# Another order of SyncE's transfers, and half of a tile's constants made by GpSimd

## The chip, the cores and the metric

The program runs on the eight cores of one Trainium2 chip. Each core takes two of the sixteen batch elements and runs the same instructions; no core waits for another. The time is the device time of the slowest core, in microseconds. A core has five engines with an instruction queue each: TensorE (matmul; its weight loads are listed apart), VectorE, ScalarE, GpSimd and SyncE, which here only issues transfers. All data transfers are issued from SyncE's queue, one after the other, and run on sixteen DMA engines, which also fetch the engines' code. The granted clock is the share of 2.4 GHz that TensorE was given; it has two levels, 1.0 and 0.5 (2.4 and 1.2 GHz).

## What is computed

A transformer block with adaptive layer norm, for x of 16 x 512 x 256 in f32:

```python
mod = (silu(c) @ wmod).reshape(B, 6, 1, 256)
sa, ca, ga, sb, cb, gb = ...            # shifts, scales, gates; |gate| is at least 0.25
h = layernorm(x) * (1 + ca) + sa
x = x + ga * attn(h)
h = layernorm(x) * (1 + cb) + sb
return x + gb * ffn(h)

def attn(x):                            # 16 heads of 16, chunks of 64 tokens
    q, k, v = rmsnorm(x @ Wq), rmsnorm(x @ Wk), rmsnorm(x @ Wv)
    gt = log_sigmoid(x @ Wgt) / 16      # log decay of each head and token
    bc = cumsum(gt within a chunk)
    A = (q k^T / 4) * where(j <= i, exp(bc_i - bc_j), 0)
    o = A v + exp(bc) q S               # S: state carried from chunk to chunk
    return (silu(x @ Wg) * rmsnorm(o)) @ Wo

def ffn(x):                             # xr, xk: mixes of x and its shift by one token
    return sigmoid(xr @ Wr.T) * (relu(xk @ Wk.T)**2 @ Wv.T)
```

## The kernel before

Both elements (e = 0, 1) of a core go through all stages together. `stage_orders()` writes out, by hand, in which order each engine issues its stages; an engine takes its stages strictly in that order and waits on semaphores, so a stage that waits holds everything behind it on its queue.

**The start.** SyncE issues the loads of x, the weights and `wmod`. The four projection weights land in `w_staged`, which is the first half (`q_flat[1][:, 0:4]`) of the second element's `q_masked`; ScalarE and VectorE split each weight into a rounded part and a rest, and the semaphore `w_rest` counts the rests. GpSimd makes the constant tiles with a row of selects. TensorE then does the projections of both elements: decay logits, queries, keys, values, gates.

**q_masked.** A chunk's scores of eight heads are one matmul against `q_masked[e]`, which holds the queries of each head on that head's own rows and zeros elsewhere. The zeros come by DMA from a zero tile (L469, 2 MB for an element), the queries by eight DMAs an element (`queries`, L484) out of `qT`. VectorE's `query_decays(e)` (L1310) overwrites `qT`'s first half in place and so waits for `q_placed[e]`.

**arg_rhs.** The decay exponents of one unit (eight heads, two chunks) are the product of `arg_lhs[e]` and `arg_rhs` (L990), with the mask inside. `arg_rhs` has 16 heads x 512 columns in bf16. Its constant rows are `mask_rhs` plus a column of `head_bias`, one addition for each head on ScalarE (`arg_constants`, L629), spread over ScalarE's list; heads 8 to 15 come late there, six of them around the first exponents. Six of its rows hold the decays' three bf16 parts for the two elements; SyncE copies them from `split[e]` (`query_rows`, L500), three DMAs for each element and each half of the heads. `exponents(e, u)` on TensorE waits, at the first unit of a half, for that half's six copies:

```python
            def exponents(e, u):
                half, t = unit(u)
                if t == 0:
                    pe.wait_ge(rhs_placed[half], 16 * len(PART_ROWS) * B)
```

**The loop.** Units u = 0 to 7 (half u // 4, token tile u % 4) of both elements alternate on TensorE: exponents (L990), scores (L1005), cross (state times decayed query, L1029), attend (L1039). ScalarE takes the exponential (L741), VectorE multiplies it with the scores (L1335). Between the first exponents and the first scores stands the gates' product `raw_gates` (L897); behind scores of unit 4 the first head constants `head_eps` (L1054). Before the loop TensorE has the key transposes (L945), decay products (L961), chunk products (L973, `chunk_products`) and the second modulation (L845).

**SyncE's list before.** After the first zeroing: `queries(1)` (which waits for the four rests, zeroes all of `q_flat[1]` and waits for that), the first half's query rows of element 0, `queries(0)`, the first half's rows of element 1, the second half's rows of both, then `attention_out`, which loads x once more into `x1[e]` (L492; `x1` lies where `wmod` was, so it waits for the gates' product), and at the end the stores. VectorE's `add_input` (L1354) reads `x1` behind the loop.

Of the kernel before, what the change touches and what calls it, by code (L numbers as in the profile page):

```python
# [45 lines left out]
def stage_orders():  # L46

    return dict(
        sync=[
            ("queries", 1), (("query_rows", 0), 0), ("queries", 0), (("query_rows", 0), 1), (("query_rows", 1), 0),  # L50
            (("query_rows", 1), 1), (("attention_out", 0), 0), (("attention_out", 0), 1), ("ffn_out", 0), ("ffn_out", 1)],
        gpsimd=[
            ("query_decays", 0), ("query_decays", 1), ("gated_outputs", 0), (("split_weights", 0), 0),
            (("split_weights", 1), 0), ("gated_outputs", 1), (("split_weights", 2), 0), ("token_shift", 0),
# [6 lines left out]
            ("queries", 0), ("keys", 0), ("decay_logits", 1), ("queries", 1), ("keys", 1), (("value_copies", 0), 0),  # L61
            (("value_copies", 0), 1), (("arg_constants", 8), 0), (("arg_constants", 9), 0), (("value_copies", 1), 1),
            ("silu_table", 0), (("value_copies", 1), 0), ("gates", 0), ("gates", 1), ("exp_table", 0), ("key_tails", 0),
            ("key_tokens", 0), ("scale_logs", 0), ("query_eps", 0), ("key_scale", 0), ("key_tails", 1), ("key_tokens",
            1), ("scale_logs", 1), ("key_scale", 1), ("decay_products", 0), (("arg_constants", 10), 0),
            ("decay_products", 1), (("exponents", 0), 0), (("arg_constants", 11), 0), (("arg_constants", 12), 0),
            (("arg_constants", 13), 0), (("exponents", 0), 1), (("arg_constants", 14), 0), (("exponents", 1), 0),
            (("arg_constants", 15), 0), (("exponents", 1), 1), ("raw_gates", 0), (("exponents", 2), 0), ("query_eps",
            1), (("exponents", 2), 1), (("exponents", 3), 0), (("exponents", 3), 1), (("exponents", 4), 0),
# [57 lines left out]
def adaln_block(nc, x, Wq, Wk, Wv, Wg, Wgt, Wo, WrT, WkT, WvT, mu_r, mu_k, cT, wmod, out):  # L127
# [15 lines left out]
    with ExitStack() as ctx:  # L143
# [11 lines left out]
        def sem(name):  # L155
            return ctx.enter_context(nc.semaphore(name))
# [128 lines left out]
        q_zeroed = sems("q_zeroed")  # L285
        rhs_const = sem("arg_rhs_constants")
        keep_ready = sem("chunk_keep_ready")
        sq_ready = sems("query_squares")
# [18 lines left out]
        lhs_ready = sems("lhs_ready")  # L307
        rhs_placed = [sem(f"rhs_placed_half{h}") for h in range(2)]
        projected = sems("projected")
# [135 lines left out]
        def _(sp):  # L445
# [26 lines left out]
            sp.wait_ge(vec_const, VEC_CONSTANTS)  # L472
            zero_by_dma(q_flat[0], q_zeroed[0])

            def queries(e):

                if e == B - 1:
                    sp.wait_ge(w_rest, 4)
                    zero_by_dma(q_flat[1], q_zeroed[1])
                sp.wait_ge(q_zeroed[e], 16)  # L480
                sp.wait_ge(qT_ready[e], 1)
                for h in range(HPH):
                    rows = slice(DH * h, DH * (h + 1))
                    sp.dma_start(q_masked[e][rows, :, h % GROUP, :], qT[e][rows]).then_inc(q_placed[e], 16)  # L484

            def attention_out(e, k):
                if k:
                    return

                sp.wait_ge(mod_product, 2)  # L490
                sp.wait_ge(gate_product, 1)
                sp.dma_start(x1[e], x_tiles[e]).then_inc(x_loaded[e], 16)  # L492

            def query_rows(e, half):

                sp.wait_ge(rhs_const, HPH * (half + 1))
                sp.wait_ge(split_step[e], SPLIT_DONE)
                heads = slice(half * HPH, (half + 1) * HPH)
                for r, row in zip(PART_ROWS, QUERY_ROWS[e]):
                    sp.dma_start(arg_rhs[row:row + 1, heads, :],  # L500
                                 split[e][r + heads.start:r + heads.stop, :]).then_inc(rhs_placed[half], 16)

# [12 lines left out]
        def _(pool):  # L515
# [81 lines left out]
            def ffn_out(e):  # L597

                if e < B - 1:
                    for n, tiles in enumerate(OUT_TILES[e]):  # L600
                        pool.wait_ge(ffn_ready[e], n + 1)
                        add_residual(g, e, tiles)

            walk("gpsimd", dict(gated_outputs=gated_outputs, split_weights=split_weights,
                      query_decays=query_decays,
# [3 lines left out]
        def _(act):  # L609
# [112 lines left out]
            def decay_products(e):  # L722
                act.wait_ge(e_ready[e], 2)
                if e:
                    act.wait_ge(q_zeroed[0], 16)
                    act.wait_ge(q_zeroed[1], 16)
                a.activation(decay_T[e], banks(e, 2), ACT.Exp, scale=1.0 / GATE_NORM).then_inc(decayT_step[e], 1)
# [80 lines left out]
        def _(pe):  # L808
# [170 lines left out]
            def exponents(e, u):  # L979
                half, t = unit(u)  # L980
                if t == 0:
                    pe.wait_ge(rhs_placed[half], 16 * len(PART_ROWS) * B)
                if u == 0:
# [147 lines left out]
        def _(dve):  # L1131
# [217 lines left out]
            def add_input(e, pair):  # L1349

                dve.wait_ge(attn_ready[e], pair + 1)
                dve.wait_ge(x_loaded[e], 32)
                part = x1[e][:, 2 * pair:2 * pair + 2, :].rearrange("p t d -> p (t d)")
                v.tensor_tensor(part, bank(e, pair), part, ALU.add).then_inc(x1_ready[e], 1)  # L1354
# [93 lines left out]
```

## Time and profile before

| | |
|---|---|
| median of the runs shown | 142.28 us (142.19 to 142.37, 2 runs) |
| the profiled execution's own time | 141.94 us |
| its span on the slowest core (core 4) | 140.4 us |
| spans of the eight cores | 135.2 to 140.4 us |
| busy on core 4: TensorE, VectorE, ScalarE, GpSimd | 121.9, 89.0, 79.7, 28.9 us |
| mean granted clock, core by core | 0.908 to 0.956 |

The span runs from a core's first to its last instruction; the own time has 1.54 us around it. All views below are of core 4, the slowest, unless a core is named. Times in a row are microseconds from the span's start; a row of a timeline merges neighbours of one kind (x8) and ends in brackets with the engine's idle time before it and what ended that. "issue" stands for time in which an engine waited for nothing that the profile shows. The queues of the DMA view are q1 for data and q8 and q14 for code.

### The profile page before, as it was taken

What the parts mean: (1) busy time and instruction counts of PE and PEld (TensorE: products, weight loads), DVE (VectorE), ACT (ScalarE), POOL (GpSimd) and SP (SyncE); (2) the same over time, 40 slices, a digit from 0 to 9 for tenths busy, and PEclk for the clock granted to TensorE, in tenths of its full rate; (3) what the DMA queues carried; (4) which work ended last, traced back from release to release, by engine and by line L of the source; (5) the groups of instructions that cost most, each with busy time, mean ns of one, the idle gap of its engine ahead of it and who ended that gap; (6) DMA issues with size and microseconds to landing.
All of it is one profiled execution on the core that took longest, in us unless ns stands there. A gap on an engine that the chain in (4) does not pass through costs nothing.

```text
span 140.4 us, 4356 instructions; the slowest of 8 cores (135.2 to 140.4 us)
## 1 busy us (share of the span) xinstructions
PE 121.9 (87%) x1589; PEld 80.3 (57%) x1591; DVE 89.0 (63%) x192; ACT 79.7 (57%) x149; POOL 28.9 (21%) x57
## 2 busy tenths in 40 slices
PE   0997799999995799399999299999989799999990
PEld 0364578889983558233555143545577464767980
DVE  5577954599389276575355514325738589899673
ACT  4757788994696879174754113587240623828500
POOL 5655500000000003300000000078980020110070
PEclk9999779999999659559999955999999999999997
DMA  1999999504945434100009000000000000000026
GB/s 22 200 284 259 312 323 378 183 0 139 307 151 80 77 60 78 33 0 0 12 15 296 8 5 0 5 5 5 0 0 5 0 2 0 0 0 0 7 74 225
DMA packets 10661, 12.46 MB, mean 89 GB/s; under 512 B 1840, under 2 KB 7568, under 8 KB 10640
## 3 DMA queue, kind: packets, MB, share of 16 engines
q1 hardware_dynamic: 10640, 12.18, 31.0%
q8 instruction: 13, 0.21, 0.6%
q14 instruction: 8, 0.07, 0.1%
HBM read 5.79 MB, written 1.05 MB: 49 GB/s over the span
## 4 chain that ended last, share of the span: by engine, by line
PE 45%; DMA 13%; SPq 13%; DVE 11%; issue 9%; ACT 5%; DVEq 1%; ACTq 0%
SPq L484 8%; PE ps L1069 8%; PE ps L1005 7%; DMA q_masked<-chunk_decay 6%; DMA x_buf<-in_L_attn_x 6%; PE ps L1029 5%; PE ps L1039 4%; PE ps L990 4%; PE ps L1059 3%; PE ps L1080 3%; PE ps L897 3%; SPq L500 2%; PE ps L829 2%; PE ps L1108 2%; PE ps L1054 2%
## 5 line engine op out<-in xcount | busy, mean ns | idle before, releaser
L1335 DVE TENSOR_TENSOR x_buf<-ps,x_buf 128x512 f32<-128x512 f32 x16 | 11.1, 691 | 20.2 <-PE ps L1005 20.2
L741 ACT ACTIVATE x_buf<-ps,kv_scale_log 128x512 f32<-128x512 f32 x16 | 11.0, 685 | 17.9 <-PE ps L990 17.9
L815 PE MATMUL ps<-chunk_keep 128*128 128x512 bf16 x34 | 10.6, 472 | 3.5 <-DVE chunk_keep L1145 3.5
L1005 PE MATMUL ps<-q_masked,k_buf 64*64 64x256 f32 x128 | 11.1, 418 | 0.0
L629 ACT ACTIVATE arg_rhs<-mask_rhs,head_bias 128x512 bf16<-128x512 bf16 x16 | 10.8, 709 | 0.0
L591 POOL TENSOR_TENSOR h_buf<-late,h_buf 128x512 f32<-128x512 f32 x2 | 2.5, 1268 | 39.1 <-ACT chunk_decay L730 39.1
L990 PE MATMUL ps<-arg_rhs,arg_lhs 128*64 128x512 bf16 x32 | 7.2, 446 | 2.4 <-DMA arg_rhs<-split 2.4
L815 PEld LDWEIGHTS ps<-chunk_keep 128*128 128x128 bf16 x35 | 4.0, 115 | 9.1 <-issue 7.0
L572 POOL TENSOR_TENSOR w_o_gated<-w_o,gate 128x512 f32<-128x512 f32 x1 | 1.3, 1274 | 33.9 <-ACT gate L678 33.9
L1039 PE MATMUL ps<-x_buf,v_pairs 64*32 64x64 f32 x512 | 7.7, 233 | 0.0
L1039 PEld LDWEIGHTS ps<-x_buf,v_pairs 64*32 64x32 f32 x512 | 5.0, 112 | 4.7 <-issue 4.7
L1108 PE MATMUL ps<-q_masked,w_fk 128*128 128x512 f32 x16 | 7.2, 592 | 0.0
L760 ACT ACTIVATE rstd<-ln_mv,eps_ln 128x4 f32<-128x4 f32 x2 | 0.6, 298 | 10.3 <-DVE ln_mv L1178 10.3
L1378 DVE SCALAR_TENSOR_TENSOR q_masked<-q_masked,mu,k_buf 128x512 f32<-128x512 f32 x8 | 6.3, 825 | 0.2 <-DVE q_masked L415 0.2
L945 PE MATMUL ps<-ident,k_buf 128*128 128x128 f32 x16 | 3.6, 364 | 2.4 <-ACT k_tail L698 2.0
L1005 PEld LDWEIGHTS ps<-q_masked,k_buf 64*64 64x64 f32 x128 | 3.4, 135 | 3.8 <-issue 2.8
L415 POOL TENSOR_TENSOR q_masked<-k_buf 128x512 f32<-128x512 f32 x2 | 2.1, 1040 | 16.2 <-ACT k_buf L771 16.2
L1059 PE MATMUL ps<-late,head_mean 128*128 128x512 f32 x8 | 5.3, 751 | 0.0
L1054 PE MATMUL ps<-h_hi,ones 128*128 128x512 f32 x8 | 3.0, 459 | 2.6 <-issue 2.6
L915 PE MATMUL ps<-w_v,h_hi 128*128 128x256 f32 x32 | 5.1, 282 | 0.0
L829 PE MATMUL ps<-h_hi,w_q 128*128 128x512 f32 x16 | 5.1, 448 | 0.0
L837 PE MATMUL ps<-ident,x_buf 128*128 128x128 f32 x32 | 4.8, 280 | 0.4 <-DVE x_buf L1182 0.4
(187 smaller groups left out, 305.5 us busy)
## 6 DMA issues: line engine op xcount, KB each, us to landing
q_masked<-chunk_decay SPq DMA_DIRECT2D x2, 2048.0 KB, 9.4
wmod_or_x<-in_L_wmod SPq DMA_DIRECT2D x4, 256.0 KB, 7.0
q_masked<-late SPq DMA_DIRECT2D x16, 64.0 KB, 2.4
wmod_or_x<-in_L_attn_x SPq DMA_DIRECT2D x2, 512.0 KB, 4.6
out<-k_buf SPq DMA_DIRECT2D x3, 256.0 KB, 2.3
x_buf<-in_L_attn_x SPq DMA_DIRECT2D x2, 256.0 KB, 4.6
x_buf<-in_L_attn_x SPq DMA_DIRECT2D x1, 512.0 KB, 8.1
wmod_or_x<-in_L_wmod SPq DMA_DIRECT2D x1, 512.0 KB, 10.9
```

Source lines behind the costliest of these rows:

```text
L484: sp.dma_start(q_masked[e][rows, :, h % GROUP, :], qT[e][rows]).then_inc(q_placed[e], 16)
L629: a.activation(arg_rhs[:, h, :].rearrange("p (n c) -> p n c", c=CHUNK), mask_rhs[:].unsqueeze(1).to_broadcast([P, CHUNKS, CHUNK]), ACT.Ide ...
L741: a.activation(probs[e][:, u % 2, :], bank(e, 2), ACT.Exp, scale=1.0 / GATE_NORM, bias=kv_scale_log[e][:, t:t + 1]).then_inc(decay_ready[e ...
L815: mm(dst, chunk_keep[:, 0:P], chunk_keep[:], start=True, stop=True)
L829: last = mm(dst, w[:, wp, k, half * P:(half + 1) * P], h_part(e, hp)[:, k, :], start=begin, stop=end)
L990: last = mm(bank(e, 2)[chunk_rows(c), :].rearrange("p (h n) -> p h n", h=HPH), arg_lhs[e][:, cols], arg_rhs[:, half * HPH:(half + 1) * HPH ...
L1005: last = mm(bank(e, r)[chunk_rows(c), 0:SCORE_COLS].rearrange("p (h n) -> p h n", h=GROUP), kT[e][chunk_rows(r), half, cols], q_masked[e][ ...
L1039: last = mm(place(e, t, q, c), v_pairs[e][chunk_rows(c), t, half * PAIRS + q].rearrange("p s d -> p (s d)")[:, parity * DH:parity * DH + 2 ...
L1059: mm(head_squares(e), head_mean[:], qT[e][:, half, :], start=False, stop=True).then_inc(ms_ready[e], 1)
L1069: last = mm(place(e, t), lhs[:, t * P:(t + 1) * P], w, start=begin, stop=end)
L1108: last = mm(bank(e, half), w_fk[:, k, half * P:(half + 1) * P], xkT[e][:, k, :], start=(k == 0), stop=(k == HALVES - 1))
L1335: v.tensor_tensor(part, scores_of(e), part, ALU.mult).then_inc(probs_ready[e], 1)
```

## The change

SyncE's list becomes: first zeroing, the free half of the second zeroing (`q_flat[1][:, 4:8]`) at once, the wait for the rests, the other half; then the queries of element 0 and of element 1, then the query rows of element 0 and 1 for all sixteen heads in one DMA each (six instead of twelve), then the reload of x, a DMA for each token tile (eight instead of two). GpSimd makes the constants of heads 8 to 15 ahead of its other stages; ScalarE keeps heads 0 to 7. The semaphores follow: one `rhs_placed` for all heads, awaited at unit 0; `rhs_pool` for GpSimd's share.

```diff
@@ -47,9 +47,11 @@
         sync=[
-            ("queries", 1), (("query_rows", 0), 0), ("queries", 0), (("query_rows", 0), 1), (("query_rows", 1), 0),
-            (("query_rows", 1), 1), (("attention_out", 0), 0), (("attention_out", 0), 1), ("ffn_out", 0), ("ffn_out", 1)],
+            ("queries", 0), ("queries", 1), ("query_rows", 0), ("query_rows", 1), (("attention_out", 0), 0),
+            (("attention_out", 0), 1), ("ffn_out", 0), ("ffn_out", 1)],
         gpsimd=[
+            (("arg_constants", 8), 0), (("arg_constants", 9), 0), (("arg_constants", 10), 0), (("arg_constants", 11), 0),
+            (("arg_constants", 12), 0), (("arg_constants", 13), 0), (("arg_constants", 14), 0), (("arg_constants", 15), 0),
             ("query_decays", 0), ("query_decays", 1), ("gated_outputs", 0), (("split_weights", 0), 0),
...
@@ -59,13 +61,11 @@
-            (("value_copies", 0), 1), (("arg_constants", 8), 0), (("arg_constants", 9), 0), (("value_copies", 1), 1),
+            (("value_copies", 0), 1), (("value_copies", 1), 1),
...
-            1), ("scale_logs", 1), ("key_scale", 1), ("decay_products", 0), (("arg_constants", 10), 0),
-            ("decay_products", 1), (("exponents", 0), 0), (("arg_constants", 11), 0), (("arg_constants", 12), 0),
-            (("arg_constants", 13), 0), (("exponents", 0), 1), (("arg_constants", 14), 0), (("exponents", 1), 0),
-            (("arg_constants", 15), 0), (("exponents", 1), 1), ("raw_gates", 0), (("exponents", 2), 0), ("query_eps",
+            1), ("scale_logs", 1), ("key_scale", 1), ("decay_products", 0),             ("decay_products", 1), (("exponents", 0), 0),             (("exponents", 0), 1), (("exponents", 1), 0),
+            (("exponents", 1), 1), ("raw_gates", 0), (("exponents", 2), 0), ("query_eps",
...
@@ -284,6 +284,7 @@
         rhs_const = sem("arg_rhs_constants")
+        rhs_pool = sem("arg_rhs_constants_by_gpsimd")
...
-        rhs_placed = [sem(f"rhs_placed_half{h}") for h in range(2)]
+        rhs_placed = sem("rhs_placed")
...
@@ -471,13 +472,13 @@
             sp.wait_ge(vec_const, VEC_CONSTANTS)
             zero_by_dma(q_flat[0], q_zeroed[0])
+            zero_by_dma(q_flat[1][:, 4:8], q_zeroed[1])
+            sp.wait_ge(w_rest, 4)
+            zero_by_dma(q_flat[1][:, 0:4], q_zeroed[1])
 
             def queries(e):
 
-                if e == B - 1:
-                    sp.wait_ge(w_rest, 4)
-                    zero_by_dma(q_flat[1], q_zeroed[1])
-                sp.wait_ge(q_zeroed[e], 16)
+                sp.wait_ge(q_zeroed[e], 16 * (e + 1))
...
@@ -489,16 +490,16 @@
-                sp.dma_start(x1[e], x_tiles[e]).then_inc(x_loaded[e], 16)
-
-            def query_rows(e, half):
-
-                sp.wait_ge(rhs_const, HPH * (half + 1))
+                for t in range(TILES):
+                    sp.dma_start(x1[e][:, t, :], x_tiles[e][:, t, :]).then_inc(x_loaded[e], 16)
+
+            def query_rows(e):
+
+                sp.wait_ge(rhs_const, HPH)
+                sp.wait_ge(rhs_pool, HPH)
                 sp.wait_ge(split_step[e], SPLIT_DONE)
-                heads = slice(half * HPH, (half + 1) * HPH)
                 for r, row in zip(PART_ROWS, QUERY_ROWS[e]):
-                    sp.dma_start(arg_rhs[row:row + 1, heads, :],
-                                 split[e][r + heads.start:r + heads.stop, :]).then_inc(rhs_placed[half], 16)
+                    sp.dma_start(arg_rhs[row:row + 1, :, :], split[e][r:r + HEADS, :]).then_inc(rhs_placed, 16)
...
@@ -601,7 +602,13 @@
+            def arg_constants(_, h):
+                pool.wait_ge(pool_const, const_count["exponents' rows"])
+                g.tensor_scalar(arg_rhs[:, h, :].rearrange("p (n c) -> p n c", c=CHUNK),
+                                mask_rhs[:].unsqueeze(1).to_broadcast([P, CHUNKS, CHUNK]), head_bias[:, h:h + 1], None,
+                                ALU.add).then_inc(rhs_pool, 1)
...
@@ -723,7 +730,7 @@
-                    act.wait_ge(q_zeroed[1], 16)
+                    act.wait_ge(q_zeroed[1], 32)
...
@@ -978,8 +985,8 @@
-                if t == 0:
-                    pe.wait_ge(rhs_placed[half], 16 * len(PART_ROWS) * B)
+                if u == 0:
+                    pe.wait_ge(rhs_placed, 16 * len(PART_ROWS) * B)
...
@@ -1349,7 +1356,7 @@
-                dve.wait_ge(x_loaded[e], 32)
+                dve.wait_ge(x_loaded[e], 16 + 16 * TILES)
```

## Rows read from the trace of the kernel before

**Rows 1.** Timeline of TensorE (start us, us, engine, line, operation, count, idle before), 55 to 64.

```profile
56.12 1.15 PE L973 MATMUL ps<-v_pairs,x_buf 64*32 64x32 f32 x78 [0.28 <-issue]
...
59.62 0.64 PE L990 MATMUL ps<-arg_rhs,arg_lhs 128*64 128x512 bf16 x2 [2.35 <-DMA arg_rhs<-split]
...
60.19 3.59 PE L897 MATMUL ps<-wmod_or_x,gate 128*128 128x512 f32 x4
```

**Rows 2.** Chain of waits (start us, us, what), 32 to 60.

```profile
32.20 8.62 DMA q_masked<-chunk_decay
...
57.26 1.96 DMA arg_rhs<-split
```

**Rows 3.** Timeline of SyncE's queue, 40 to 50.

```profile
40.96 5.89 SPq L484 DMA_DIRECT2D q_masked<-late  x8
...
47.00 2.18 SPq L500 DMA_DIRECT2D arg_rhs<-split  x3
```

**Rows 4.** Timeline of TensorE, around 80.

```profile
80.00 0.47 PE L1054 MATMUL ps<-h_hi,ones 128*128 128x512 f32 x1 [2.58 <-issue]
```

**Rows 5.** DMA by queue, packets, MB, share; 74.5 to 77.4, then 77.4 to 78.6.

```profile
q1 hardware_dynamic: 909, 0.90, 92.2%
...
q8 instruction: 1, 0.02, 5.2%
```

**Rows 6.** Table of stretches: length, busy us (instructions), granted clock, DMA share, GB/s.

```profile
56.70:63.30 6.60, 4.25 (x40) 1.77 (x28) 4.61 (x7) 2.55 (x5) 1.26 (x1) 0.50 0.05 9
...
80.00:84.00 4.00, 4.00 (x61) 2.05 (x62) 0.29 (x1) 0.69 (x1) 0.00 (x0) 0.57 0.02 4
84.00:88.00 4.00, 4.00 (x50) 1.36 (x53) 1.69 (x3) 1.28 (x2) 0.00 (x0) 0.58 0.00 0
```

**Rows 7.** Chain of waits, 82 to 89.

```profile
82.51 1.06 PE ps L1005 x8
...
87.92 0.59 PE ps L1005 x8
```

**Rows 8.** Timeline of VectorE, the decays' last split.

```profile
43.87 0.42 DVE L1258 CAST split<-h_buf 32x512 bf16<-32x512 f32 x1
```

**Rows 9.** Timelines of VectorE, its two query decays, and of GpSimd, the second of its own.

```profile
57.58 1.16 DVE L1310 TENSOR_TENSOR late<-late,h_buf 128x512 f32<-128x512 f32 x1 [2.69 <-DMA q_masked<-late]
...
65.12 0.68 DVE L1310 TENSOR_TENSOR late<-late,h_buf 128x512 f32<-128x512 f32 x1
...
56.93 1.26 POOL L591 TENSOR_TENSOR h_buf<-late,h_buf 128x512 f32<-128x512 f32 x1 [1.40 <-ACT chunk_decay L730]
```

**Rows 10.** Timeline of GpSimd.

```profile
15.37 1.16 POOL L528 TENSOR_SCALAR_AFFINE_SELECT head_mean<-head_mean 128x128 f32<-128x128 f32 x2
...
94.90 0.61 POOL L583 CAST w_q<-w_r 128x512 fp32r<-128x512 f32 x1 [0.25 <-POOL w_fv_gated L572]
...
99.59 1.73 POOL L572 TENSOR_TENSOR w_o<-w_o,gate 128x512 f32<-128x512 f32 x1
```

**Rows 11.** Timelines of VectorE and TensorE, 24 to 27.

```profile
24.71 0.69 DVE L1238 TENSOR_TENSOR h_lo<-h_buf,h_hi 128x512 fp32r<-128x512 f32 x1
...
25.64 0.63 PE L881 MATMUL ps<-h_lo,w_gt 128*128 128x512 f32 x2
```

**Rows 12.** Timeline of ScalarE, 53 to 55.

```profile
53.95 0.71 ACT L629 ACTIVATE arg_rhs<-mask_rhs,head_bias 128x512 bf16<-128x512 bf16 x1
```

**Rows 13.** Cores: span and mean granted clock.

```profile
core 2: 138.9 us, clock 0.926
...
core 4: 140.4 us, clock 0.908
```

**Rows 14.** Timeline of TensorE on core 2.

```profile
58.44 0.64 PE L990 MATMUL ps<-arg_rhs,arg_lhs 128*64 128x512 bf16 x2 [0.42 <-DMA arg_rhs<-split]
...
79.69 0.69 PE L1054 MATMUL ps<-h_hi,ones 128*128 128x512 f32 x2 [2.30 <-issue]
```

**Rows 15.** Table of stretches on core 2.

```profile
80.00:84.00 4.00, 4.00 (x62) 1.68 (x60) 1.06 (x2) 0.97 (x2) 0.00 (x0) 0.64 0.01 4
```

More of the change, by code:

```diff
@@ L602, in ffn_out @@
                         add_residual(g, e, tiles)
-            walk("gpsimd", dict(gated_outputs=gated_outputs, split_weights=split_weights,
+            def arg_constants(_, h):
[3 more added lines that the diff above has]
+                                ALU.add).then_inc(rhs_pool, 1)
+            walk("gpsimd", dict(arg_constants=arg_constants, gated_outputs=gated_outputs, split_weights=split_weights,
                       query_decays=query_decays,
```

## Prediction

> **What bounds the kernel now.** The page comes first: TensorE is busy for 121.9 of 140.4 us, so the questions are where it stands idle and where it runs at its lower clock. The list of its instructions in order of time, with the idle time before each, answers the first [rows 1]. TensorE ends the chunk products at 57.27 and starts the first exponents at 59.62: 2.35 us idle, ended by the landing of a query row in `arg_rhs`. The chain of waits, followed back from there [rows 2], goes through SyncE: that landing took 1.96 us after an issue at 57.26, which stood behind a row of other issues, the first of them at 40.96, and that one waited for the zeroing of `q_masked`, a transfer of 8.62 us issued at 32.20. SyncE's own list shows the issues: eight query copies in 5.89 us, then three rows in 2.18 [rows 3]; eight more copies follow and three more rows, the last at 57.26, and behind them the second half's six, which wait for ScalarE's constants.
>
> The second place is 77.42 to 80.00: 2.58 us idle before the head constants' matmul, ended by "issue", that is by nothing on an engine [rows 4]. The view of the DMA shows what lies there: until 77.4 the data queue filled 92% of the sixteen engines with the reload of x, and no load of TensorE's code (q8) is in that stretch; the 16 KB load comes right behind it, between 77.4 and 78.6 [rows 5]. I read the gap as a code load held up by the 2 x 512 KB of x.
>
> The table of stretches gives the clock [rows 6]: 0.50, the lower level (1.2 GHz), from 56.7 to 63.3, so from the end of the small chunk products on, through the idle time and the gate product; and 0.57 and 0.58 in 80 to 88, right after the second gap. At 0.57 of 4 us the lower level held for 3.44 us, at 0.58 for 3.36: 6.8 us together. Eight score matmuls take 1.06 us there and 0.59 at 2.4 GHz [rows 7].
>
> **The change, part by part.** Durations are those of the profiled execution, which took 141.94 us (span 140.4 and 1.54 around it), 0.34 below the median of 142.28.
>
> *SyncE's order.* Only one half (1 MB) of the second zeroing still stands behind the weights' rounding at 32.2; the first half goes out at 18 to 20 us, behind the first zeroing. The first element's copies no longer wait for the second zeroing: eight issues from about 33 to 38.9 (5.89 us). The second's wait for the last 1 MB, at worst the 8.62 us of the 2 MB, so 40.9; they end by 46.8. The rows follow, six instead of twelve, twice 2.18 us: 51.2, and 1.96 to land: 53.2. Their data are there at 44.29 [rows 8]. TensorE wants them at 57.27: at least 4.1 us to spare. VectorE's query decay, which waited 2.69 us for the same copies [rows 9], goes ahead as well; next it would be the second element's products at 57.3 that hold it, and TensorE needs their scan only behind the gate product.
>
> What is the idle 2.35 us worth? If the clock rises when it did, the idle time is filled with work at the lower clock, worth 2.35 x 0.59/1.06 = **1.3 us**. If the work brings it up at once, it is 2.35 plus half of the gate product's 3.59 [rows 1], **4.1**. I take 1.6, near the first, because the clock had fallen while the chunk products still ran, and they are not touched.
>
> *Reload of x.* It starts at the gate product's end, now about 61.5 (57.27 + 0.64 + 3.59), since SyncE has nothing else left to wait for, in eight pieces of 128 KB instead of two of 512. No engine needs x before the residual add behind the whole loop, so its landing is off the path. It leaves the stretch around 77; a code load among 128 KB pieces has less ahead of it. Bounds: none of 2.58 goes, or all. The nearest row for a code load under moderate traffic is the 0.28 us in the chunk products, among the query copies [rows 1]. I keep 0.4 and take **2.2**. The Trainium skill (DMA: Bandwidth & Descriptors, Queues, rings and completion order) says that a DMA engine takes turns between queues, a whole packet of descriptors at a time; the code load that runs only when the data end fits it. If that leaves a quarter of the wait, 0.65, the sum would be 0.25 us higher.
>
> *The clock after that gap.* Without the gap no reason for the fall is left. 6.8 us at the lower level lose 1 - 0.59/1.06 = 44% of themselves: **3.0 us** (0 if it falls all the same).
>
> *GpSimd's eight constants.* They start at 16.5, when its selects end. GpSimd has no row of this form; casts of 128x512 take 0.61, its slowest work on that size 1.73 [rows 10]. Eight take 4.9 to 13.8 us and end between 21.4 and 30.4, long before SyncE asks at 45 to 47, and before its query decays, which stand behind them on its queue and wait for ScalarE's decay products. The cost is VectorE's: the same product took 1.16 us beside a product on GpSimd (56.93 to 58.19) and 0.68 alone [rows 9]. VectorE's splits of the second element end at 25.40, and TensorE reads the last one's result in the pass that runs 25.64 to 26.27, at about 25.9 [rows 11], 0.5 to spare. Two products at 0.48 more and two casts alike would be 1.5 late, so 1.0 lost, if GpSimd is still busy; nothing is lost if it ended at 21.4. I take **0.3** lost (0 to 1.0); a gain is excluded, since work is only added there.
>
> *ScalarE* loses eight additions of 0.71 us. The one at 53.95 stands between the two decay products [rows 12], the others beside TensorE's own work; TensorE reads the second product only after the first exponents. Nothing is counted.
>
> Sum for core 4: 141.94 - 1.6 - 2.2 - 3.0 + 0.3 = **135.4**. The time is that of the slowest core, though, and the cores differ: core 2's span is 138.9 [rows 13] with only 0.42 idle at the first place and 2.30 at the second [rows 14], and its clock in 80 to 84 is 0.64, so 2.9 us low [rows 15]. It has 138.9 + 1.54 - 0.2 - 1.9 - 1.3 + 0.3 = **137.3**. Which core ends last is chance from run to run; I forecast the middle, **136.4**.
>
> **The rivals.**
> 1. *The second gap is no held-up code load, and stays.* Against it: the load sits at the gap, right behind the data. For it: the profile names no releaser. The Trainium skill (Runtime: NRT & Kernel Launch, Instruction fetch mechanics) says that TensorE's instructions stream in 16 KiB blocks and that crossing one is mostly hidden; the 2.58 us row speaks otherwise, but if the rule holds, this rival does. Gap and clock stay: 141.94 - 1.6 + 0.3 = 140.6. Chance 0.15.
> 2. *The gap goes, the clock falls all the same* somewhere in the loop: 141.94 - 1.6 - 2.2 + 0.3 = 138.4. Chance 0.10.
> 3. *The clock follows the work at 57.* Core 4: 141.94 - 4.1 - 2.58 - 3.0 = 132.3; core 2, with half the gate product (1.8): 140.44 - 0.2 - 1.8 - 2.3 - 1.3 = 134.8; middle 133.6. Chance 0.12.
> 4. *Slower: the spread reload catches two code loads.* In eight pieces from 61 on it lies over the head of the loop, which needs code as well. If two loads stall TensorE as the one at 77 did, and the clock falls each time, one stall of 5.6 becomes two: 141.94 - 1.6 + 0.3 + 5.6 = 146.2. It decides from where SyncE issues faster than the engines drain; at 0.73 us an issue, as for the rows, pieces of 128 KB make 180 GB/s, where the reload now moves 0.90 MB in 2.9 us, 310 [rows 5]. Chance 0.05.
> 5. *It doesn't do what it says: the rows come no sooner*, because GpSimd is late. It would need (50.9 - 16.5)/8 = 4.3 us each (50.9 is 57.27 - 1.96 - 4.4). 141.94 - 2.2 - 3.0 + 0.3 = 137.0. Chance 0.02.
>
> **The numbers.** The forecast has 0.56. Faster by over 2% (below 139.4, about what a measurement of this kernel can tell from no change) are the forecast and rivals 2, 3 and 5: 0.80. Within 2% is rival 1: 0.15; slower rival 4: 0.05. The range 133.0 to 139.6 holds the forecast, both cores' sums, a GpSimd cost of 1.0 and rivals 2, 3 and 5; rivals 1 and 4, 0.20 together, are left out.
>
> **What would show it.** Right: no idle time before the first exponents and none over 0.6 before the head constants; the last query row lands before 54; the reload lies at 61 to 67; the clock stays at 1.00 from about 64 on; eight additions on GpSimd end before 31. Wrong: the "issue" gap stands in its old place without x beside it (rival 1); a new gap among the first exponents, with a code load behind x (rival 4); a clock under 1.00 after 66 (rival 2); TensorE waiting for VectorE's splits near 25 for over 1 us.

## The result, and the profile after

The changed kernel takes **137.92 us** (median of 11 runs, 137.46 to 140.26) where the kernel before takes 142.11 (10 runs of the same job). The ratio is 0.9732 with a 95% interval of 0.9679 to 0.9784: faster, by 4.2 us. The forecast was 136.4 in a range of 133.0 to 139.6, a gain of 5.9. So the direction and the range held, and the time is 1.5 us above the forecast. The profiled execution took 138.09 us; its slowest core is now core 2, at 136.2 us where it had 138.9 [rows 13], and core 4 went from 140.4 to 135.6.
The page of the changed kernel: its head, the busy times, and the granted clock in 40 slices.

```profile
span 136.2 us, 4353 instructions; the slowest of 8 cores (131.3 to 136.2 us)
...
PE 119.5 (88%) x1589; PEld 79.0 (58%) x1591; DVE 90.7 (67%) x192; ACT 74.9 (55%) x141; POOL 43.3 (32%) x65
...
PEclk9999959999999955959995999999999999999999
```

From 75 us on there is no digit below 9; the last 5, the slice from 71.5 to 74.9, is taken up below. SyncE's queue on core 2 (start, us, line, operation, count) shows the new order:

```profile
20.98 13.16 SPq L470 DMA_DIRECT2D q_masked<-chunk_decay  x3
34.31 12.65 SPq L485 DMA_DIRECT2D q_masked<-late  x16
47.16 3.81 SPq L502 DMA_DIRECT2D arg_rhs<-split  x6
61.88 3.68 SPq L494 DMA_DIRECT2D wmod_or_x<-in_L_attn_x  x8
```

Three zeroings, then all sixteen query copies in one run, ended at 46.96, the six rows behind them at 50.97, and at 61.88 the reload of x. TensorE on the same core (start, us, line, tiles, count, idle before):

```profile
57.13 0.93 PE L980 MATMUL ps<-v_pairs,x_buf 64*32 64x32 f32 x78 [0.37 <-issue]
58.12 0.64 PE L997 MATMUL ps<-arg_rhs,arg_lhs 128*64 128x512 bf16 x2
58.68 3.12 PE L904 MATMUL ps<-wmod_or_x,gate 128*128 128x512 f32 x4
...
67.52 0.43 PE L1046 MATMUL ps<-x_buf,v_pairs 64*32 64x64 f32 x24
69.41 0.32 PE L1046 MATMUL ps<-x_buf,v_pairs 64*32 64x64 f32 x8 [1.47 <-issue]
...
71.44 1.13 PE L1012 MATMUL ps<-q_masked,k_buf 64*64 64x256 f32 x8
...
78.46 0.72 PE L1061 MATMUL ps<-h_hi,ones 128*128 128x512 f32 x2
```

L997, the first exponents, follows the chunk products without a wait: the 2.35 of [rows 1] (0.42 on this core, [rows 14]) is gone. L1061, the head constants, has no idle time before it: the 2.58 of [rows 4] is gone from there too. But **a new gap stands at 69.41**, 1.47 us, inside the attend matmuls and again ended by "issue"; and the eight score matmuls at 71.44 take 1.13 us, near the 1.06 of the lower clock in [rows 7]. Core 4 has the new gap twice:

```profile
69.14 0.32 PE L1046 MATMUL ps<-x_buf,v_pairs 64*32 64x64 f32 x8 [1.73 <-issue]
...
73.48 0.66 PE L1012 MATMUL ps<-q_masked,k_buf 64*64 64x256 f32 x8 [0.59 <-issue]
```

What lies beside it is seen in the DMA by queue on core 2 (packets, MB, share) from 66 to 67: the reload fills the engines, and a load of TensorE's code is among it, the picture of [rows 5] eleven microseconds earlier.

```profile
q1 hardware_dynamic: 298, 0.27, 93.7%
q8 instruction: 1, 0.02, 7.4%
```

All eight cores have these stalls in the loop, one or two each, 0.86 to 2.32 us in sum and 1.45 on average (idle times of 0.3 us or more). The table of stretches (length, busy by engine, granted clock, DMA share, GB/s) shows what followed: core 2, the first row, fell to the lower clock; core 4, the other rows, stayed at the higher through the time in which it had 0.57 [rows 6].

```profile
72.00:74.00 2.00, 2.00 (x53) 0.89 (x50) 0.69 (x1) 0.11 (x1) 0.00 (x0) 0.50 0.00 0
```

```profile
76.00:80.00 4.00, 3.80 (x118) 1.98 (x110) 3.26 (x5) 1.87 (x3) 0.00 (x0) 1.00 0.02 4
80.00:84.00 4.00, 4.00 (x71) 1.74 (x64) 2.28 (x4) 1.39 (x3) 0.00 (x0) 1.00 0.02 4
```

Because the cores differ by several microseconds, the kernels are compared below by the **mean over the eight cores** of the stretches of TensorE, worked out from the starts and ends of its instructions in each trace. "Early" runs from the first decay logits to the first key transposes, "idle" is the time ahead of the first exponents, "loop" runs from the first scores to the last instruction ahead of the head constants, "gap" is the idle time ahead of those, "late" runs from there to the first matmul of the attention output. One profiled execution stands behind each row, so a few tenths mean little.

| kernel | early | idle | exponents to scores | loop | gap | late |
|---|---|---|---|---|---|---|
| before | 28.81 | 2.03 | 4.10 | 13.96 | 2.27 | 20.44 |
| changed | 29.21 | 0.05 | 3.72 | 15.75 | 0.07 | 19.22 |
| e1_order_only | 28.60 | 0.02 | 3.52 | 14.09 | 2.16 | 21.15 |
| e2_split_only | 28.60 | 1.83 | 4.09 | 13.97 | 0.80 | 19.37 |
| e3_unsplit | 29.66 | 0.04 | 3.47 | 16.19 | 0.03 | 19.22 |
| e4_no_reload | 29.24 | 0.01 | 3.63 | 13.97 | 0.10 | 19.26 |
| e5_scalar_constants | 28.81 | 0.02 | 3.56 | 17.05 | 0.09 | 19.29 |
| e6_paced | 29.11 | 0.05 | 3.54 | 14.83 | 0.16 | 19.22 |
| e8_order_split | 28.77 | 0.03 | 3.62 | 14.36 | 0.96 | 19.17 |
| e9_order_paced | 28.73 | 0.02 | 3.69 | 14.31 | 0.38 | 19.17 |
| e10_paced16 | 28.69 | 0.01 | 3.47 | 13.83 | 0.20 | 19.23 |
| e11_changed_again | 29.52 | 0.03 | 3.86 | 15.90 | 0.10 | 19.25 |

### The profile page after: what moved, and what is told of

Its sections match the earlier page's. It is cut to its first block, busy times and chain, and to the rows that moved or that the text cites. A ratio compares the mean times of both kernels' runs of the same rounds, so it can differ in the third digit from the quotient of the medians.

```text
span 136.2 us, 4353 instructions; the slowest of 8 cores (131.3 to 136.2 us)
## 1 busy us (share of the span) xinstructions
PE 119.5 (88%) x1589; PEld 79.0 (58%) x1591; DVE 90.7 (67%) x192; ACT 74.9 (55%) x141; POOL 43.3 (32%) x65
## 4 chain that ended last, share of the span: by engine, by line
PE 67%; DVE 9%; issue 8%; DMA 6%; ACT 3%; SPq 2%; DVEq 1%; ACTq 0%
PE ps L836 13%; PE ps L1076 8%; PE ps L1012 7%; DMA x_buf<-in_L_attn_x 6%; PE ps L1046 5%; PE ps L1036 5%; PE ps L997 4%; PE ps L922 4%; PE ps L1087 3%; PE ps L1115 3%; PE ps L888 2%; PE ps L904 2%; PE ps L1066 2%; PE ps L980 2%; PE ps L1061 2%
## 5 line engine op out<-in xcount | busy, mean ns | idle before, releaser
L607 POOL TENSOR_SCALAR arg_rhs<-mask_rhs,head_bias 128x512 bf16<-128x512 bf16 x8 | 14.0, 1770 | 0.0
L822 PE MATMUL ps<-chunk_keep 128*128 128x512 bf16 x34 | 9.4, 429 | 3.5 <-DVE chunk_keep L1152 3.5
L592 POOL TENSOR_TENSOR h_buf<-late,h_buf 128x512 f32<-128x512 f32 x2 | 3.2, 1609 | 25.9 <-ACT chunk_decay L737 25.9
L997 PE MATMUL ps<-arg_rhs,arg_lhs 128*64 128x512 bf16 x32 | 7.0, 431 | 0.1
L442 POOL TENSOR_TENSOR k_buf<-k_buf,wmod_or_x 128x512 f32<-128x512 f32 x2 | 2.5, 1292 | 10.4 <-DVE k_buf L1408 10.4
L636 ACT ACTIVATE arg_rhs<-mask_rhs,head_bias 128x512 bf16<-128x512 bf16 x8 | 5.4, 707 | 0.0
```

Source lines behind the costliest of these rows:

```text
L607: g.tensor_scalar(arg_rhs[:, h, :].rearrange("p (n c) -> p n c", c=CHUNK), mask_rhs[:].unsqueeze(1).to_broadcast([P, CHUNKS, CHUNK]), head ...
L822: mm(dst, chunk_keep[:, 0:P], chunk_keep[:], start=True, stop=True)
L997: last = mm(bank(e, 2)[chunk_rows(c), :].rearrange("p (h n) -> p h n", h=HPH), arg_lhs[e][:, cols], arg_rhs[:, half * HPH:(half + 1) * HPH ...
```

## Experiments

My theory: two independent causes, the late query rows (idle) and a code load of TensorE held up by the reload of x (gap, and the clock behind it); the changed kernel only moves the meeting of code load and reload into the loop. The rivals: the gap is a consequence of the late start, or a cost of code that comes whatever the DMA does.

**e1_order_only**: of the change, only SyncE's order. The rows stay in halves and the reload undivided.

```diff
-            ("queries", 1), (("query_rows", 0), 0), ("queries", 0), (("query_rows", 0), 1), ...
+            ("queries", 0), ("queries", 1), (("query_rows", 0), 0), (("query_rows", 0), 1), ...
...
+            zero_by_dma(q_flat[1][:, 4:8], q_zeroed[1])
+            sp.wait_ge(w_rest, 4)
+            zero_by_dma(q_flat[1][:, 0:4], q_zeroed[1])
...
```

> The kernel before with the new order of SyncE's zeroing and queries alone; ScalarE still makes all constants, the rows still go in halves, x is reloaded in two transfers of 512 KB behind them. Theory (two separate stalls: late query rows at the first exponents, a code load of TensorE held up behind the reload of x): the idle time before the first exponents (2.0 us as a mean over the cores) goes to under 0.2, the gap before the head constants stays at 1.5 to 3 us with the clock falling after it; time 139.5 to 140.5. Rival (the gap before the head constants follows from the late start of the loop): it goes as well, and the time is near the changed kernel's 137.9.

Measured: 139.63 us, ratio 0.9805 (0.9713 to 0.9897). TensorE on core 1, and the stretch behind the gap:

```profile
57.22 0.64 PE L990 MATMUL ps<-arg_rhs,arg_lhs 128*64 128x512 bf16 x2
...
77.90 1.19 PE L1054 MATMUL ps<-h_hi,ones 128*128 128x512 f32 x2 [2.30 <-issue]
```

```profile
80.00:84.00 4.00, 4.00 (x52) 1.39 (x50) 1.75 (x3) 1.28 (x2) 0.00 (x0) 0.50 0.01 4
```

The idle time ahead of the exponents is gone on every core, the gap stays (2.16 on average) and the clock falls behind it on all eight. So the gap does not come from the late start of the loop.

**e2_split_only**: of the change, only the eight pieces of the reload, at the old place.

```diff
-                sp.dma_start(x1[e], x_tiles[e]).then_inc(x_loaded[e], 16)
+                for t in range(TILES):
+                    sp.dma_start(x1[e][:, t, :], x_tiles[e][:, t, :]).then_inc(x_loaded[e], 16)
...
-                dve.wait_ge(x_loaded[e], 32)
+                dve.wait_ge(x_loaded[e], 16 + 16 * TILES)
```

> The kernel before with the reload of x in eight transfers of 128 KB instead of two, in its old place, and nothing else. Theory (code load behind the reload): less data ahead of each code load, so the stalls between the first scores and the head constants, the gap itself included, fall from about 2.5 us to about 1.5 as a mean over the cores, and lie in another place; idle before the first exponents stays at 2.0; time 140.3 to 141.8. Rival (the gap belongs to its place in TensorE's list): gap of 2.3 us before the head constants as before, time 142.1.

Measured: 138.81 us, ratio 0.9746 (0.9665 to 0.9827): below the 140.3 to 141.8 expected, and as much as the whole change. On core 4 the DMA by queue from 74 to 76 (packets, MB, share), then TensorE and the stretch behind it; last, the same two rows on core 2:

```profile
q1 hardware_dynamic: 466, 0.43, 72.1%
q8 instruction: 1, 0.02, 3.5%
```

```profile
78.08 0.71 PE L1055 MATMUL ps<-h_hi,ones 128*128 128x512 f32 x2 [0.59 <-issue]
...
80.00:84.00 4.00, 4.00 (x70) 1.68 (x66) 2.01 (x4) 1.67 (x3) 0.00 (x0) 1.00 0.00 0
```

```profile
77.93 0.71 PE L1055 MATMUL ps<-h_hi,ones 128*128 128x512 f32 x2 [1.68 <-issue]
...
80.00:84.00 4.00, 4.00 (x53) 1.27 (x46) 1.98 (x3) 1.12 (x3) 0.00 (x0) 0.60 0.00 0
```

Nothing but the division of the reload differs from the kernel before. The code load now goes among the data (it starts at 73.3 to 75.2 on the eight cores, before at 74.9 to 78.2), the gap shrinks from 2.27 to 0.80, and the clock holds on the seven cores whose gap is 1.21 or less; only core 2, with 1.68, loses it. That the gap comes from the reload is shown by this, and by the next but one; that it is a wait for code is shown at the end of this section.

**e3_unsplit**: the changed kernel with the reload in two transfers again, at the early place.

```diff
-                for t in range(TILES):
-                    sp.dma_start(x1[e][:, t, :], x_tiles[e][:, t, :]).then_inc(x_loaded[e], 16)
+                sp.dma_start(x1[e], x_tiles[e]).then_inc(x_loaded[e], 16)
...
```

> The changed kernel with the reload of x again as two transfers of 512 KB, all else kept. Theory (code load behind the reload): one stall of 2 to 3 us within 7 us of the first scores instead of 0.4 to 1.7 in two places, and a lower clock after it on some cores; time 138 to 140. Rival (the stalls near 66 to 72 us have nothing to do with the transfers): 137.9, stalls as in the changed kernel.

Measured: 140.32 us (138.95 to 142.53), without a ratio. Its trace shows the place of the stalls (TensorE on core 0):

```profile
68.94 0.32 PE L1045 MATMUL ps<-x_buf,v_pairs 64*32 64x64 f32 x8 [1.74 <-issue]
```

They stand where the changed kernel has them, 0.6 to 2.0 us and, on five cores, a second of 0.6 to 1.1, not clearly larger; the loop is 16.19 against 15.75. The expectation of clearly larger ones missed. One thing in the traces could be why: the two big transfers flow for 3.4 to 5.1 us on the eight cores, the eight small ones of the changed kernel for 5.4 to 6.9, so these lie in the way longer. What the division is worth at the early place stays open.

**e4_no_reload**: the changed kernel without the reload; the residual add uses what lies in the buffer instead of x.

```diff
-                for t in range(TILES):
-                    sp.dma_start(x1[e][:, t, :], x_tiles[e][:, t, :]).then_inc(x_loaded[e], 16)
...
-                dve.wait_ge(x_loaded[e], 16 + 16 * TILES)
+                dve.wait_ge(x_loaded[e], 16)
+                dve.wait_ge(gate_product, 1)
```

> The changed kernel without the reload of x, so that the residual add uses what lies in its buffer (the output is not the block's). Theory (code load behind the reload): no stall over 0.4 us from the first scores to the head constants, which takes 13.7 us on every core instead of 15.8; time 135.2 to 136.3. Rival (stalls not from the transfers): stalls of 0.4 to 1.7 us stay, time 137.9.

Measured: 137.07 us, ratio 0.9603 (0.9474 to 0.9732); 135.2 to 136.3 was expected. TensorE on core 2 and, below it, on core 4:

```profile
75.36 0.72 PE L1059 MATMUL ps<-h_hi,ones 128*128 128x512 f32 x2
```

```profile
72.18 0.66 PE L1010 MATMUL ps<-q_masked,k_buf 64*64 64x256 f32 x8 [0.59 <-issue]
...
76.75 0.73 PE L1059 MATMUL ps<-h_hi,ones 128*128 128x512 f32 x2 [0.48 <-issue]
```

Seven cores have no stall over 0.4 in the loop; it takes 13.97 instead of 15.75, near the 13.7 expected. The time came out higher since the stretch from the attention output to the end takes 39.5 us as a mean where the changed kernel has 38.5; the cause of that is not shown. The code loads are still there, and cost little when no reload stands before them. The Trainium skill (Runtime: NRT & Kernel Launch, Instruction fetch mechanics) says that crossing from one 16 KiB block of instructions to the next is mostly hidden: this trace agrees. The kernel before, with its gap of 2.27, doesn't: in these runs the crossing is hidden only where little stands before the load.

**e5_scalar_constants**: the changed kernel with the constants of heads 8 to 15 on ScalarE, early in its list.

```diff
-            (("arg_constants", 8), 0), (("arg_constants", 9), 0), ...      # GpSimd's list
+            ... ("keys", 1), (("arg_constants", 9), 0), (("value_copies", 0), 0), ...   # ScalarE's
...
-                sp.wait_ge(rhs_const, HPH)
-                sp.wait_ge(rhs_pool, HPH)
+                sp.wait_ge(rhs_const, HEADS)
```

> The changed kernel with the constants of heads 8 to 15 back on ScalarE, but early: one behind round_weights 1, one behind the keys, six around the value copies; the rows still go for all heads at once. Theory (GpSimd's eight additions slow VectorE, and TensorE pays for it between the first decay logits and the first key transposes): that stretch falls from 29.2 us as a mean over the cores to 28.6, the rest stays; time 0.3 to 0.8 under the changed kernel's. Rival (the longer stretch is chance of the clock): it stays near 29.2 as a mean, and the time is the changed kernel's or up to 0.6 above it, since ScalarE is later with its value copies.

Measured: 138.80 us, ratio 0.9736 (0.9665 to 0.9808), no better than the changed kernel, where 0.3 to 0.8 less was expected. The early stretch gives back 0.4 (28.81), but the loop takes 17.05, which the expectation did not have. On core 5, TensorE, and the DMA by queue from 66 to 67 and from 67 to 68:

```profile
69.56 0.39 PE L1043 MATMUL ps<-x_buf,v_pairs 64*32 64x64 f32 x8 [2.84 <-issue]
```

```profile
q1 hardware_dynamic: 184, 0.17, 59.6%
q14 instruction: 1, 0.01, 10.3%
...
q1 hardware_dynamic: 61, 0.05, 16.5%
q8 instruction: 1, 0.02, 6.0%
```

Here a second engine's code (q14) is loaded in the same microseconds as TensorE's (q8), and both behind the reload. That the move of eight instructions from one engine's list to another shifted their code loads into each other is likely, but not shown. What GpSimd costs VectorE is seen in the early stretch, and is taken up below.

**e6_paced, e8_order_split, e9_order_paced**: what if the reload gives way? e6 is the changed kernel with each piece issued only after the next step of the loop; e8 is e1 and e2 together, which leaves out of the change the rows for all heads at once and GpSimd's constants; e9 is e8 with the wait of e6.

```diff
                 for t in range(TILES):
+                    sp.wait_ge(probs_ready[0], TILES * e + t + 1)
                     sp.dma_start(x1[e][:, t, :], x_tiles[e][:, t, :]).then_inc(x_loaded[e], 16)
```

> The changed kernel with its eight pieces of the reload paced by the loop: piece n waits until VectorE has done n units of the first element, so one piece each 3.4 us instead of one each 0.48 us. Theory (code loads wait behind the reload's pieces): the stalls of 0.4 to 1.7 us at 66 to 73 us go, the stretch from the first scores to the head constants falls from 15.8 to 13.7 to 14.1 us as a mean, the time to 135.8 to 136.6. Rival (the stalls come from the code loads alone, which are slower than the loop): stalls stay, time 137.9.

> The kernel before with two parts of the change: the new order of zeroing and queries, and the reload in eight pieces; rows still in halves, all constants on ScalarE in their old places, so the reload comes behind the second half's rows at about 69 us and not at 61. Theory (the parts add up: the order is worth the 2.0 us of idle time, the split most of the gap before the head constants and the clock behind it, and GpSimd's share and rows for all heads are worth nothing): idle 0.0, gap 0.8, time 136.0 to 137.2, below the changed kernel. Rival (rows for all heads, and with them the early reload, carry a part of the gain): 137.9 to 139.

> As the run before it, with the eight pieces of the reload also paced by the units of the loop. Theory (code loads wait behind the reload's pieces): no idle time over 0.5 us from the first exponents to the head constants, 13.7 to 14.1 us between the first scores and them, no fall of the clock behind; time 135.4 to 136.4, the lowest of all. Rival (one piece is enough to hold a code load up): small stalls of 0.3 to 0.8 us spread over the loop, time as the run before it.

Measured: e6 136.88 us, ratio 0.9612 (0.9539 to 0.9686), just above the 135.8 to 136.6 expected; e8 138.55, 0.9723 (0.9654 to 0.9793), which misses the 136.0 to 137.2 expected; e9 136.17, 0.9573 (0.9493 to 0.9654), as expected but for stalls of up to 0.86. The largest stalls of the loop on each page's core, first e6, then e8, then e9:

```profile
72.25 0.66 PE L1013 MATMUL ps<-q_masked,k_buf 64*64 64x256 f32 x8 [0.59 <-issue]
```

```profile
73.69 0.66 PE L1006 MATMUL ps<-q_masked,k_buf 64*64 64x256 f32 x8 [0.59 <-issue]
78.72 0.71 PE L1055 MATMUL ps<-h_hi,ones 128*128 128x512 f32 x2 [0.93 <-issue]
```

```profile
72.43 0.66 PE L1007 MATMUL ps<-q_masked,k_buf 64*64 64x256 f32 x8 [0.86 <-issue]
76.91 0.71 PE L1056 MATMUL ps<-h_hi,ones 128*128 128x512 f32 x2 [0.38 <-issue]
```

Loop and gap together: 15.82 in the changed kernel, 15.32 in e8, 14.99 in e6, 14.69 in e9. Each time the wait between the pieces (e6 against the changed kernel, e9 against e8) takes 0.6 to 0.8 us from it. e8 is as fast as the changed kernel and e9 as e6, within their intervals: rows for all heads at once and constants on GpSimd buy nothing that these runs can see. The two halves of e8 gained 1.95% (e1) and 2.5% (e2) alone and 2.8% together, which looks as if they overlapped. But that is the time of the slowest core, and which core that is is chance. The mean span of the eight cores, over the executions of each kernel and against its own runs of the kernel before, falls by 2.35 us in e1, 2.55 in e2 and 4.85 in e8 (standard errors about 0.3): the two parts do add up. In the changed kernel (e11, below) it falls by 3.4, so its other two parts give nothing on top.

**e10_paced16, e11_changed_again**: e10 is e1 with the reload in sixteen pieces of 64 KB, each behind one more step of the loop; e11 is the changed kernel, run beside it.

```diff
+                for u in range(2 * TILES):
+                    t, rows = u // 2, slice(CHUNK * (u % 2), CHUNK * (u % 2 + 1))
+                    for b in range(B):
+                        sp.wait_ge(probs_ready[b], u + 1)
+                        sp.dma_start(x1[b][rows, t, :], x_tiles[b][rows, t, :]).then_inc(x_loaded[b], 16)
...
```

> The order alone with the reload paced, as the lowest run so far, but in sixteen pieces of 64 KB (64 rows of a token tile), one behind each unit of each element. Theory (a code load waits for what is queued ahead of it, in proportion): the stalls that were left (0.4 before the head constants, 0.6 to 0.9 once near 70 us) halve; the stretch from the first scores to the head constants, the gap included, falls from 14.7 to 14.2 us as a mean; time 135.4 to 136.2. Rival (what is left is not the reload, or each transfer costs a code load the same whatever its size): stalls stay or grow in number, time 136.0 to 137.

> The changed kernel itself, beside the last one on the same chip and against the same runs of the kernel before: a ratio of 0.970 to 0.976 and 137.7 to 138.9 us, stalls of 0.4 to 1.7 us between 66 and 73 us, if the first result holds.

Measured: e10 135.63 us, ratio **0.9575** (0.9515 to 0.9634); e11 138.13, 0.9761 (0.9702 to 0.9820), which repeats the first result. e10 beats both kernels, but its ratio is e9's: the finer pieces shorten the stalls, and a gain in time from that is not shown. On core 7, SyncE's list, TensorE's first head constants, and the stretches around them:

```profile
69.71 20.39 SPq L496 DMA_DIRECT2D wmod_or_x<-in_L_attn_x  x15
```

```profile
75.08 0.71 PE L1058 MATMUL ps<-h_hi,ones 128*128 128x512 f32 x2
```

```profile
72.00:76.00 4.00, 3.89 (x118) 2.03 (x116) 2.54 (x5) 1.48 (x3) 0.00 (x0) 1.00 0.33 87
76.00:80.00 4.00, 3.94 (x102) 1.88 (x92) 3.07 (x5) 2.44 (x4) 0.00 (x0) 1.00 0.24 67
```

Fifteen of the sixteen pieces are in the first row. The reload takes over 20 us at a third of the DMA's share or less, and only two cores have a stall over 0.3 (0.38; 0.59 and 0.66): loop and gap are 14.03, what they are without any reload (14.07 in e4). The Trainium skill (DMA: Bandwidth & Descriptors, Queues, rings and completion order) has a DMA engine take turns between queues, a packet at a time. That a code load goes earlier among smaller pieces (e2) agrees. That TensorE still waits up to 1.7 us among pieces of 128 KB issued back to back shows that taking turns alone doesn't keep it from waiting; and the load that ran only behind the data [rows 5], which the prediction called fitting, is not what turns by packet would make one expect: on q14 a load of 8 KB went through among the data there, at 75.43 and in 0.51 us.

**What the stalls are.** The traces also settle whether these are waits for code. Between the chunk products and the attention output, in all twelve kernels and on all cores, every idle time of TensorE above 0.36 us that ends in "issue" stands before one of four instructions of its list: one in the chunk products, one in the attends, one in the scores, and the first head constants. Counted in matmuls and weight loads, the second lies 488 behind the first, the third and fourth 248 each behind the one before. On core 4 of the kernel before, q8 brings 16 KB of code at 66.75 and again at 71.00, and 256 matmuls and weight loads start between the two; the next piece comes 6.47 us later, at 77.47, behind the reload and inside the stall of 2.58. So the places are fixed by TensorE's code, and the reload decides at which of them it waits and how long.

## Why the prediction came out as it did

**The step that failed is the reload's** (2.2 of 2.58 gained, "keep 0.4"). The gap did leave its place, and it was a held-up code load, so rival 1 falls. But it was not dissolved; it moved. Gap and loop together went from 16.23 to 15.82 on average, a gain of 0.4 instead of about 2. On core 4 the stalls sum to 2.32 against 2.58, and gap and loop together even grew from 16.29 to 16.98. This is rival 4 far below its price: its two stalls came, 1.45 us together on average, where it had two of 5.6 with the clock behind each. The price of an issue was wrong, too. I took 0.73 us from the query rows, which made the reload slower than the DMA drains; SyncE issued the eight pieces in 3.68 us, 0.46 each, and 128 KB in 0.46 us are 285 GB/s. On core 2 the last was issued by 65.56 and the data flowed until 69.57, 157 GB/s from their start at 62.88. So SyncE did issue faster than the engines drained; the condition that rival 4 names was met, and it should have had far more than 0.05, at a smaller price. The row for "moderate traffic" that I took the 0.4 from, 0.28 in [rows 1], had far less traffic around it: from 55 to 56.2 the data queue took 36% of the engines there, against the 94% from 66 to 67 shown above.

**The idle time ahead of the exponents** was right and under-priced. It is gone on every core (2.03 to 0.05), the rows are issued by 50.97 and the gain goes on behind it: exponents to scores take 3.72 instead of 4.10, as the time at the lower clock in that stretch falls from 3.9 to 3.1 as a mean. That is 2.4 us on average: part of rival 3 (the clock follows the work). On core 4 it is 2.2 where I had 1.6, on core 2 1.0 where I had 0.2.

**The clock behind the gap** was right in kind: "late" went from 20.44 to 19.22. On core 4 this stretch gave 2.6 (forecast 3.0), on core 2 1.45 (1.3); the mean over the cores is 1.2, because two of them had no fall before. What rival 2 said happened on core 2 alone, once.

**GpSimd** was right in place, mechanism and size. Its eight additions took 1.77 us each on core 2, just above the upper bound of 1.73 (1.68 to 1.83 on the eight cores), and ended there at 30.2; the latest core ended at 32.0, one past the 31 named:

```profile
16.15 14.04 POOL L607 TENSOR_SCALAR arg_rhs<-mask_rhs,head_bias 128x512 bf16<-128x512 bf16 x8
```

VectorE's splits beside them on core 4, and TensorE's pass that reads them:

```profile
22.65 0.99 DVE L1245 TENSOR_TENSOR h_lo<-h_buf,h_hi 128x512 fp32r<-128x512 f32 x1
23.56 0.69 DVE L1243 CAST h_hi<-h_buf 128x512 fp32r<-128x512 f32 x1
24.36 0.99 DVE L1245 TENSOR_TENSOR h_lo<-h_buf,h_hi 128x512 fp32r<-128x512 f32 x1
...
23.72 1.38 PE L888 MATMUL ps<-h_hi,w_gt 128*128 128x512 f32 x4
24.94 1.02 PE L888 MATMUL ps<-h_lo,w_gt 128*128 128x512 f32 x2
```

The product takes 0.99 instead of 0.69, and the matmuls on `h_lo` 1.02 instead of 0.63 [rows 11]: the list shows no idle time of TensorE, only longer instructions. From the starts of this pass and of the next, it takes 1.75 us on average where it took 1.40 (1.40 in e1 too), so 0.35 lost, forecast 0.3. In e5, with these constants on ScalarE, it is 1.55 and VectorE's normalisation is back at its old speed; the 0.15 left over is not explained.

**Adding up** the means: idle and exponents -2.4, loop and gap -0.4, late -1.2, early +0.4, and -0.4 in the stretches ahead of the decay logits and around the chunk products, where no step lay: -4.0, beside -4.2 in the medians. The forecast's terms, as the mean of cores 2 and 4, were -0.9, -2.05, -2.15 and +0.3: -4.8. So the reload's was 1.6 too large and the clock's 0.9, and the first 1.5 too small, which hid most of that: that the sum lies so near is luck. The other 1.1 of the forecast's -5.9 was no term at all: I set the sum against the middle of a slow core and a quicker one, 141.2, while the median of the runs was 142.28. That the cores would even out is not what happened: the slowest span stands 2.1 us above the mean of the eight, as it stood 2.3 above it before.

Of the signs named: the head constants without a gap, the rows before 54 and, on seven of eight cores, GpSimd before 31 came; the reload was issued at 61.9 to 65.6 but its data flowed until 69.5, not 67; the clock stayed at its higher level through the loop on seven of eight cores; and the sign named for rival 4, a new gap in the loop with a code load behind x, is what was found.

## What to carry to other kernels

A gap that the profile puts down to "issue" and that lies at the end of a bulk transfer is worth a look at the instruction queue's rows: when the transfer is not urgent, don't just move or divide it, pace it, one small piece behind each step of the loop that must not starve for code. When you move a burst, list what else uses the DMA at the new place, the code loads too, and take the price of an issue from the same queue with the same size, or leave both ends open. And judge each part of a combined change alone: here the order and the division carry it, and the other two parts buy nothing that these runs can see.

## What the runs showed of the hardware

- **A code load has a cost that depends on what stands before it**: TensorE waited 2.27 us on average behind two transfers of 512 KB, 0.80 among eight of 128 KB at the same place, 0.20 among paced ones of 64 KB, 0.10 without any. The stalls stand at fixed places of its code, and in the kernel before TensorE started again 1.4 to 1.7 us after the load of 16 KB had ended.
- **Not each of these stalls costs the clock.** In the changed kernel core 2 fell to 1.2 GHz after 1.47 us and core 4 stayed at 2.4 GHz after 1.73; in e2 only the core with 1.68 fell. The runs don't settle what decides.
- **GpSimd's addition of a constant with one broadcast input** takes 1.77 us for 128x512, two and a half times ScalarE's 0.71 [rows 12], and VectorE beside it is slowed: four normalisations of 128x256 from 1.38 to 2.32 us, a product of two inputs in SBUF from 0.69 to 0.99. The two rows are of e5 and of the changed kernel:

```profile
18.68 1.38 DVE L1186 TENSOR_SCALAR x_buf<-x_buf,ln_mv,rstd 128x256 f32<-128x256 f32 x4
```

```profile
18.66 2.32 DVE L1189 TENSOR_SCALAR x_buf<-x_buf,ln_mv,rstd 128x256 f32<-128x256 f32 x4
```
